# Macaron block (FFN, causal attention, FFN): fold of the q/k weights placed later, identity casts placed at once, 12 warm-up matmuls, new scheduler priorities

### Which function is being tuned?

```python
x = x + 0.5 * ffn(layernorm(x), w_gate, w_up, w_down)      # int32 weights / 127, hidden 768
x = x + attn(layernorm(x), wq, wk, wv, wo, head_dirs, scale)
x = x + 0.5 * ffn(layernorm(x), w_gate, w_up, w_down)      # the same FFN once more

def ffn(x):  return (silu(x @ wg.T) * (x @ wu.T)) @ wd.T
def attn(x): # 16 heads; q3, k3 have 3 numbers per head, v has 16
    q_on_dir = einsum('bhtd,hd->bht', q3, head_dirs)
    k_on_dir = einsum('bhtd,hd->bht', k3, head_dirs)
    scores = (q3 @ k3.T) * scale + q_on_dir[..., :, None] * k_on_dir[..., None, :]
    return (softmax(causal(scores)) @ v) @ wo
```

### Which lines change?

FOLD becomes a task that the scheduler may take only after the last product h of the first FFN's first chunk (`("HM", 0, 5)`), and then at once (rank -9999). The identity casts that stood at its end become a task of their own (ID), ready from the start at rank -8, with a semaphore of their own. The second group of warm-up matmuls has 12 instead of 6. `fills` moves into space shared with `probs`. The simulated costs of the copies, products, h_lo and maxima parts are altered, many priorities now differ by range, FFN block or head group, and all their values are new.

```diff
-WARMING = (22, 6)
+WARMING = (22, 12)
...
-RANK = {"FFN": (0.4, 201.5, 42, 319.0, 111.1), "DOWN": (-35.9, -30.1, -615.0, 80.5, 502.7), "V": (530.8, 1120.8),
-        "MX": (30.4, -148.7, -46.5), "S": (-192.7, -35.4, -211.5), "PV": (248.3, 95.4, 158.0),
...
-        "LN": (-36.0, 219.8, -470.9, -3.1, -1320.8, 377.1, 336.6), "MR": 191.4, "EX": 144.4, "SI": -375.5,
-        "HM": 451.6, "BUSY": 28, "MOST": {"MX": 4, "S": 206, "G": 8, "U": 77}, "HELD": {"MX": 167.6, "S": 333.9},
-        "LOW": 15}
+RANK = {"FFN": (-806.3, 495.2, 1, 4510.2, -43.9), "DOWN": (-837.0, 921.2, -12453.4, 254.3, 851.9),
...
+        "MX": (-1082.3, 561.1, 403.6, -24.4, 446.2, -878.4, 654.9, -642.2, -206.2, -201.8, 540.1, 929.1),
+        "S": (615.2, -466.4, 119.0, -325.7, -250.6, -1830.4, -235.5, -173.0, -590.9, 237.2, -377.5, 616.3),
+        "PV": (726.3, 1006.6, 578.0, 101.5, 4948.4, -175.2, 73.8, 851.9, 1673.3, 4871.8, -799.8, 328.6),
...
+        "LN": (-955.8, -177.1, 1711.1, -12456.7, 653.6, -300.8, -201.4), "MR": (-257.2, 694.9, 3778.5),
+        "EX": (-997.4, 680.2, 853.6), "SI": (1184.0, 1673.1, 873.4, 923.6, -887.0),
+        "HM": (1756.7, 72.8, 91.3, 376.5, 695.2), "BUSY": 40, "MOST": {"MX": 5, "S": 200, "G": 94, "U": 134},
+        "HELD": {"MX": 582.0, "S": 944.6}, "LOW": 19}
...
-        add("scalar", ("HW", *key), 520, 1.1, after=[("LW", *key)])
-        add("vector", ("XW", *key), 600, 1.2, after=[("LW", *key)])
+        add("scalar", ("HW", *key), 600, 1.1, after=[("LW", *key)])
+        add("vector", ("XW", *key), 645, 1.2, after=[("LW", *key)])
...
-    add("vector", ("FOLD",), 1800, 3, after=[("LS", 0)])
+    add("vector", ("ID",), 500, -8)
+    add("vector", ("FOLD",), 2200, -9999, after=[("LS", 0), ("ID",), ("HM", 0, MH - 1)])
...
-        product, copy, combine = 1.68 * cols + 45, 46 + 0.84 * cols, 76 + 1.04 * cols
+        product, copy, combine = 1.68 * cols + 58, 64 + 0.84 * cols, 76 + 1.04 * cols
...
+                elif kind == "ID":
                     dve.wait_ge(consts_done, 5)
-                    nc.vector.tensor_copy(ident_bf[:], ident[:]).then_inc(fold, 1)
-                    nc.vector.memset(ident_q[:], 0.0).then_inc(fold, 1)
-                    dve.wait_ge(fold, 6)
+                    nc.vector.tensor_copy(ident_bf[:], ident[:]).then_inc(idents, 1)
+                    nc.vector.memset(ident_q[:], 0.0).then_inc(idents, 1)
+                    dve.wait_ge(idents, 2)
...
-                    nc.vector.tensor_copy(*of_rows).then_inc(fold, 1)
+                    nc.vector.tensor_copy(*of_rows).then_inc(idents, 1)
...
-                        pe.wait_ge(fold, 7)
+                        pe.wait_ge(fold, 4)
...
-                        pe.wait_ge(fold, 7)
+                        pe.wait_ge(idents, 3)
```

More of the change, by code:

```diff
@@ L358, in plan @@
             if q is None:
-                add("scalar", ("XC", l, k), 46 + 0.84 * cols, 1, after=[("XT", l, k)], frees=[(("XT", l, k), None)])
+                add("scalar", ("XC", l, k), 64 + 0.84 * cols, 1, after=[("XT", l, k)], frees=[(("XT", l, k), None)])
                 continue
-            add("scalar", ("XC", l, k), 46 + 0.84 * cols, 1, after=[("XT", l, k)] + ([("U", q - 2, MH - 1)] if q >= 2 else []))
+            add("scalar", ("XC", l, k), 64 + 0.84 * cols, 1, after=[("XT", l, k)] + ([("U", q - 2, MH - 1)] if q >= 2 else []))
             add("vector", ("XL", l, k), 76 + 1.04 * cols, 1, after=[("XC", l, k)], frees=[(("XT", l, k), None)])
@@ L377, in plan @@
             was = lambda kind, k: [(kind, (n - k) // MH, (n - k) % MH)] if n >= k else []
-            add("scalar", ("SI", q, m), copy, RANK["SI"],
+            add("scalar", ("SI", q, m), copy, RANK["SI"][q],
                 after=[("G", q, m)] + begun + was("HM", 3) + ([("TB",)] if q == NQ - 1 else []),
@@ L382, in plan @@
                 add("vector", ("HA", q, m), combine, 1.5, after=[("SI", q, m)], frees=[(("G", q, m), None)])
-            add("vector", ("HM", q, m), combine, RANK["HM"], after=[("HA" if BY_TANH[q] else "SI", q, m), ("U", q, m)] +
+            add("vector", ("HM", q, m), combine, RANK["HM"][q], after=[("HA" if BY_TANH[q] else "SI", q, m), ("U", q, m)] +
                 was("HL", 3), frees=[(("U", q, m), None)])
@@ L386, in plan @@
                 after=[("HM", q, m)] + ([("D", q - 1, m, HALVES[q - 1] - 1)] if q else []))
-            add("gpsimd", ("HL", q, m), 60 + 2.25 * cols, 1, after=[("HH", q, m)])
+            add("gpsimd", ("HL", q, m), 119 + 2.27 * cols, 1, after=[("HH", q, m)])
             for h in range(HALVES[q]):
@@ L423, in plan @@
                 first = [("MP", a - 2)] if u == 0 and a >= 2 else []
-                add("tensor", ("MX", a, u, j), (rows, 55 * len(masks)), RANK["MX"][r],
+                add("tensor", ("MX", a, u, j), (rows, 55 * len(masks)), RANK["MX"][a],
                     after=[("LD", c, g, k) for k in range(2)] + [("FILL",)], banks=1)
-                add("vector", ("MR", a, u, j), 65 * len(pieces) + 1.04 * columns(pieces), RANK["MR"],
+                add("vector", ("MR", a, u, j), 65 * len(pieces) + 1.04 * columns(pieces), RANK["MR"][r],
                     after=[("MX", a, u, j)] + first, frees=[(("MX", a, u, j), None)])
@@ L430, in plan @@
             add("vector", ("MB", a), 200, 0, after=last)
-        add("gpsimd", ("MP", a), 1350, 0, after=([("MB", a)] if c else last) + ([("MT", a - 1)] if a else []))
+        add("gpsimd", ("MP", a), 1200, 0, after=([("MB", a)] if c else last) + ([("MT", a - 1)] if a else []))
         add("tensor", ("MT", a), 20 + 108 * tiles, 0, after=[("MP", a)], banks=1)
-        add("scalar", ("MC", a), 46 + 0.84 * cols, 0, after=[("MT", a)], frees=[(("MT", a), None)])
+        add("scalar", ("MC", a), 64 + 0.84 * cols, 0, after=[("MT", a)], frees=[(("MT", a), None)])
         for u, (pieces, masks) in enumerate(EXPS[r]):
@@ L439, in plan @@
             for j in range(HPG):
-                add("tensor", ("S", a, u, j), (rows, 55 * len(masks)), RANK["S"][r], after=[("MC", a)], banks=1)
-                add("scalar", ("EX", a, u, j), (1330 if n == j == 0 else 46) + 0.84 * columns(pieces), RANK["EX"],
+                add("tensor", ("S", a, u, j), (rows, 55 * len(masks)), RANK["S"][a], after=[("MC", a)], banks=1)
+                add("scalar", ("EX", a, u, j), (1330 if n == j == 0 else 64) + 0.84 * columns(pieces), RANK["EX"][r],
                     after=[("S", a, u, j), ("SI", 1, MH - 1)] + old, frees=[(("S", a, u, j), None)])
-            add("tensor", ("PV", a, u), 60 + 1.68 * columns(pieces), RANK["PV"][r],
+            add("tensor", ("PV", a, u), 60 + 1.68 * columns(pieces), RANK["PV"][a],
                 after=[("EX", a, u, HPG - 1)] + [("VC", c, h) for h in range(2)] +
@@ L446, in plan @@
         old = [b for b in range(r) if CHUNK_OF[b] != c]
-        add("scalar", ("O", a), 46 + 0.84 * cols, 0,
+        add("scalar", ("O", a), 64 + 0.84 * cols, 0,
             after=[("PV", a, len(EXPS[r]) - 1)] + [("OT", a - 2) for _ in range(1) if a >= 2])
@@ L455, in plan @@
             add("tensor", ("TO", r, k), 120 * tiles, RANK["TO"], after=[("ON", a)], banks=1)
-            add("scalar", ("TC", r, k), 46 + 0.84 * cols, 1,
+            add("scalar", ("TC", r, k), 64 + 0.84 * cols, 1,
                 after=[("TO", r, k)] + [("WO", b, HALVES[2 + b] - 1, KC - 1) for b in old], frees=[(("TO", r, k), None)])
@@ L531, in macaron @@
         on_dir_sum = sb("on_dir_sum", [P, KC, H], F32)
-        fills = sb("fills", [NCH * HEAD_ROWS, 2, P], BF16)
         ident_bf = sb("ident_bf", [P, P], BF16)
@@ L553, in macaron @@
         w_f32 = Layout(nc, lay.offset).sb("w_f32", [P, 3 * NW], F32)
+        fills = Layout(nc, lay.offset + 12 * NW).sb("fills", [NCH * HEAD_ROWS, 2, P], BF16)
         probs = sb("probs", [P, PROBS, HPG, CHUNK], F32)
-        assert 3 * NW <= PROBS * HPG * CHUNK and lay.offset <= nc.sbuf_usable_end
+        assert 3 * NW + P <= PROBS * HPG * CHUNK and lay.offset <= nc.sbuf_usable_end
         w_ints = w_f32[:, :].bitcast(I32)
@@ L582, in macaron @@
             "staging_free", "v_ones_set", "parts_cleared", "masks_cleared", "masks_done")
-        qk_cleared, fold = sems("qk_cleared", "fold")
+        qk_cleared, fold, idents = sems("qk_cleared", "fold", "idents")
         stats_done, mv_done, vareps_done, rstd_done, xn_done = sems(
```

### What did one profiled run look like?

The page is one execution under the profiler, slowest core; times in us unless marked ns, Lnnn a source line. Parts: engine busy times, 40 slices in busy tenths (PEclk is TensorE's granted clock), DMA queues, the critical chain, the costliest instruction groups (busy, mean ns, idle before and its releaser), DMA issues.

```text
span 224.1 us, 5169 instructions; the slowest of 8 cores (222.0 to 224.1 us)
## 1 busy us (share of the span) xinstructions
PE 213.5 (95%) x1906; PEld 131.3 (59%) x1906; DVE 163.1 (73%) x383; ACT 137.7 (61%) x286; POOL 57.1 (25%) x111
## 2 busy tenths in 40 slices
PE   7956999999899999999999999999999999999993
PEld 2434898879655434444455455455444455699992
DVE  3885855651799868799999999989999713266351
ACT  2463462471232878878785587859888898737440
POOL 1513481376203101101101302106601011006262
PEclk9997999999999999999999999999999999999999
DMA  6984000015235220000000000000000000000112
GB/s 132 262 231 137 0 4 0 0 27 138 78 105 164 70 95 27 0 3 3 0 3 0 3 3 3 0 0 3 0 3 0 3 4 0 3 1 3 47 47 97
DMA packets 10920, 9.51 MB, mean 42 GB/s; under 512 B 2256, under 2 KB 10896, under 8 KB 10896
## 3 DMA queue, kind: packets, MB, share of 16 engines
q1 hardware_dynamic: 10896, 9.18, 14.2%
HBM read 6.15 MB, written 3.03 MB: 41 GB/s over the span
## 4 chain that ended last, share of the span: by engine, by line
PE 87%; DMA 4%; SPq 3%; ACT 2%; issue 1%; DVE 1%; ACTq 0%
PE banks L1072 25%; PE banks L1194 16%; PE o_ps L1253 15%; PE banks L1163 11%; PE banks L1207 11%; DMA x<-x_in 4%; PE banks L1264 3%; SPq L677 2%; PE banks L1127 2%; PE banks L1227 2%; ACT probs L883 2%; PE banks L1235 1%; PE banks L1215 1%; PE banks L1218 1%; SPq L669 1%
## 5 line engine op out<-in xcount | busy, mean ns | idle before, releaser
L883 ACT ACTIVATE probs<-banks 128x512 f32<-128x512 f32 (+2 forms) x160 | 80.3, 568 | 21.4 <-PE banks L1207 11.5
L1021 DVE TENSOR_REDUCE maxima<-banks 128x1 f32<-128x512 f32 (+3 forms) x128 | 67.0, 579 | 6.0 <-PE banks L1207 5.1
L1072 PE MATMUL banks<-x_hi,w_hi 128*128 128x512 f32 (+1 forms) x120 | 42.7, 374 | 1.6 <-DVE x_lo L972 1.6
L1072 PE MATMUL banks<-x_lo,w_hi 128*128 128x512 f32 (+1 forms) x120 | 40.7, 358 | 1.9 <-issue 1.9
L777 POOL TENSOR_TENSOR h_lo<-h_sb,h_hi 128x512 fp32r<-128x512 f32 (+1 forms) x30 | 31.7, 1074 | 37.4 <-ACT h_hi L849 37.4
L1253 PE MATMUL o_ps<-probs,v_aug 128*32 128x256 f32 (+3 forms) x576 | 39.2, 385 | 0.1
L1194 PE MATMUL banks<-k_rows,q_rows 30*128 30x512 bf16 (+3 forms) x192 | 34.1, 329 | 1.0 <-ACT v_aug L865 0.8
L1021 DVE TENSOR_REDUCE maxima_own<-banks 128x1 f32<-128x256 f32 (+2 forms) x64 | 27.9, 479 | 2.7 <-PE banks L1207 2.5
L1194 PE MATMUL banks<-q_rows,k_rows 30*128 30x256 bf16 (+3 forms) x288 | 29.5, 273 | 0.0
L841 ACT ACTIVATE act_sb<-banks 128x512 f32<-128x512 f32 (+1 forms) x30 | 15.2, 513 | 23.0 <-PE banks L1072 14.4
L1072 PEld LDWEIGHTS banks<-x_hi,w_hi 128*128 128x128 f32 x120 | 23.2, 193 | 6.2 <-DVE x_lo L972 2.1
(11 more groups left out here) (86 smaller groups left out, 232.2 us busy)
## 6 DMA issues: line engine op xcount, KB each, us to landing
rows_dram<-qk_parts SPq DMA_DIRECT2D x12, 144.0 KB, 3.0
q_rows<-rows_dram SPq DMA_DIRECT2D x8, 128.0 KB
k_rows<-rows_dram SPq DMA_DIRECT2D x8, 128.0 KB
out<-x SPq DMA_DIRECT2D x4, 256.0 KB, 2.2
w_f<-w_gate SPq DMA_DIRECT2D x3, 256.0 KB, 5.7
w_f<-w_up SPq DMA_DIRECT2D x3, 256.0 KB, 6.4
w_f<-w_down SPq DMA_DIRECT2D x3, 256.0 KB, 8.2
x<-x_in SPq DMA_DIRECT2D x4, 128.0 KB, 2.8
```

Of the source, the lines that this page charges most:

```text
L883: nc.scalar.activation(probs[:, unit % PROBS, j, 0:n], bank(("S", a, u, j))[:, 0:n], ACT.Exp).then_inc(exp_done, 1)
L1021: last = nc.vector.tensor_reduce(to, bank(("MX", a, u, j))[:, o:o + n], AX_X, ALU.max)
L1072: op = nc.tensor.matmul(to, stationary, moving, start=(first and k == 0), stop=(last and k == len(ops) - 1))
```

### What were the times without the change?

| | before |
|---|---|
| median of 3 runs | 230.2 us (228.61 to 231.65) |
| the profiled execution | 225.85 us, span of its slowest core 224.1 us |
| spans of the 8 cores | 222.0 to 224.1 us, granted clock 0.992 to 1.000 |
| PE busy | 213.5 us (95% of the span), 1906 matmuls |
| DVE busy | 163.1 us (73%) |
| ACT busy | 137.7 us (61%) |
| POOL busy | 57.1 us (25%) |
| chain that ended last | PE 87%, DMA 4%, SPq 3%, ACT 2%, issue 1%, DVE 1% |

### What happened to the run time?

Faster: a run takes 1.2% less time than it did.

| | before | changed |
|---|---|---|
| median of 10 runs | 229.07 us (226.26 to 231.65) | 225.47 us (223.87 to 226.53) |
| ratio | | 0.988, 95% interval 0.983 to 0.993 |
| profiled execution, span of its slowest core | 225.85 us, 224.1 us | 224.81 us, 223.0 us |
| spans of its 8 cores | 222.0 to 224.1 us | 219.4 to 223.0 us |
| PE / DVE / ACT / POOL busy | 213.5 / 163.1 / 137.7 / 57.1 us | 214.0 / 164.5 / 138.0 / 56.8 us |

The account below looks back on a forecast made before the run. The prediction took TensorE to bound the kernel, busy 213.5 of 224.1 us. Warm-ups 0.3, fold and casts 0.2 and priorities 1.6 made 2.1 us, giving 228.1 us from 230.2, range 223.5 to 232.0.

Parts of the forecast that it names:

- The identity cast and the fold leave a stretch in which VectorE isn't what TensorE waits for: Moving the fold and the 1.27 us identity cast on VectorE frees nothing TensorE waits for; both credited with 0.2 us.
- the early place of the casts costs nothing: At the kernel's start, the casts' early place falls where VectorE waits for x; shares the 0.2 us credited with the fold.
- The twelve warm-ups: At the start, twelve end near 12.97 us, ahead of the first product at 13.10 us; credited with 0.3 us.
- The gap at the branch: TensorE's 1.94 us of idleness before products resume at 19.39 us, behind the flag's reduce; stays unless the new order mends it.
- The priorities: Over the other 200 us, better grouping of four heads' small matmuls and fewer array-use switches bring 0.5 to 1%, 1.6 us.
- The way to the other side: In attention, late VectorE maxima idle TensorE 12 times 0.5 us, about 236 us; slower by over 2% had chance 0.10.
- The change removes none of that work; it adds six warm-up matmuls and reorders the rest: Whole kernel: TensorE's 213.5 us and VectorE's attention work stay, with only six warm-up matmuls added.

### Why was the prediction right, and where it was wrong?

The prediction was 228.1 us from 230.2, 2.1 us or 0.9% less, and within 2%; measured were 225.47 us and a ratio of 0.988 (0.983 to 0.993), inside the range of 223.5 to 232.0. Direction and size hold. The terms of the sum don't all, and that the sum came out near is partly luck: one term was far too small, another isn't seen, and the largest came near for a reason that didn't hold.

The main cause of the outcome: TensorE waits less for VectorE and for the rows of q and k; its work didn't shrink (213.5 us busy before, 214.0 us after). The largest part that a run takes out by itself is that the fold of the q/k weights no longer stands in VectorE's queue ahead of the products h that empty TensorE's banks. On cores that kept their clock (at least 0.995 of full speed over the kernel) the kernel takes 219.55 us instead of 222.7. Of these 3.1 us, moving the fold and the casts alone in the old kernel brought 1.2 us (221.5 us). The new order of attention behind that brought another 0.65 us (220.85 us, from only 12 core records). The remaining 1.3 us came with the new order ahead of attention, the branch and the warm-ups together. The shares depend on the order in which they are added: taken out of the changed kernel last, the fold's place is worth 2.55 us (222.1 us). In time no part alone showed a gain: with the fold alone the ratio to before was 1.0008 (0.9938 to 1.0077, too wide to show or exclude one), with fold and attention 1.0021 (0.998 to 1.0062), with everything but the fold 1.0059 (1.0008 to 1.011), with everything 0.988.

Most of the remaining 1.3 us lies between the first down projection and the first maxima product, which have the same TensorE tasks between them in both orders. The changed kernel takes 28.75 to 28.78 us there on seven of eight cores and 29.85 us on the one that waits 1.03 us for k's rows. With only the fold and attention's order changed, all eight cores wait for those rows and take 29.49 to 30.25 us. Up to the first down projection the changed kernel's cores at full clock (27.08 to 27.46 us) are no earlier than most of those with the fold alone (26.90 to 28.06 us), so the branch and the warm-ups bring little.

- "The identity cast and the fold leave a stretch in which VectorE isn't what TensorE waits for", 0.2 us. This step failed; the term measured 1.2 us in the old order and 2.55 us in the new one, on cores at full clock. The page of before shows a core whose clock was low just then (0.78), so its TensorE was late by itself; cores at full clock have TensorE idle for 0.91 us behind the fold. With the fold put back into the changed kernel TensorE idled 2.31 us and the time went from 225.47 to 228.68 us. What the step overlooked is that the h products behind the fold in VectorE's queue empty TensorE's banks, and that the fold's instructions stretch beside GpSimd: two small multiplies took 0.33 us alone and 2.15 us next to GpSimd's subtraction h_lo.
- That the early place of the casts costs nothing was right: there they took 0.34, 0.11 and 0.22 us, and VectorE still waited 0.65 and 1.31 us for x.
- The twelve warm-ups "fill an idle 1.59 us and cost nothing": right. The 0.3 us credited to them isn't seen: the changed kernel with six took 225.47 us, and 219.45 against 219.55 us at full clock. Nor did they prevent the low clock around the branch: in the profiled executions two of eight cores had it (0.75 and 0.89 from 16.8 to 22.4 us), as two had before, and with six none did. With them 48 of 96 core records stayed at full clock, without 20 of 80.
- The gap at the branch was said to stay unless the new order mends it: it stayed, 1.81 us for 1.94, with two more products begun ahead of it.
- The priorities were given 1.6 us "from better grouping and fewer switches". The size was near (1.9 us at full clock if the fold is counted first, 0.55 us if it is counted last), the reason and the place were not. The changes between row, column and full use of the array, counted in the two orders from the first maxima product to norm 5 (counted from 0), are 249 before and 250 after. What fell is a wait, as these rows show, from 58 to 188 us of two cores at full clock, first before's core 2, then the changed kernel's core 7 (total us, times, longest):

```profile
PEld banks L1194 <- DVE maxima L1021: 4.5, 13, 0.8
PEld banks L1194 <- DVE maxima_own L1021: 2.9, 6, 0.8
```

```profile
PEld banks L1200 <- DVE maxima_own L1027: 2.5, 7, 0.8
PEld banks L1200 <- DVE maxima L1027: 2.1, 6, 0.8
```

  The weight loads of the row products wait 4.6 us for maxima instead of 7.4, while those that wait for exponentials go from 9.1 to 10.6 us. The wait goes with attention's order: with the fold alone moved it is 7.4 us, with fold and attention 4.7 us. That it makes the gain is argued and not shown. The stretch as a whole takes 132.2 to 132.9 us on the eight cores of before and 131.7 to 131.8 us on the changed kernel's five that kept their clock in it. More came ahead of attention: the first q/k product starts at 42.05 us instead of 44.36, and on seven of eight cores the first maxima product no longer waits, where on seven of eight of before it was held for 0.40 to 1.24 us, mostly by k's rows.
- The way to the other side, VectorE handing over its maxima late, didn't happen in the changed kernel, but it is real: before's attention order behind the new head, its seam repaired, had waits of 0.67, 0.50 and 0.38 us for maxima within 4 us, and took 228.26 us.
- "The change removes none of that work; it adds six warm-up matmuls and reorders the rest" left out six filler matmuls that the new schedule issues near 59 us. What they do for the time wasn't measured.

Still open: what the branch and the order of the first FFN's second chunk bring each by itself, and why cores differ in whether the clock falls at 55 to 90 us. No run took these apart.

### What carries over to other kernels?

On a program where several cores run the same code, look also at a core that kept its clock: the slowest one can hide a wait behind its own slow TensorE. A small task nobody is waiting for is dear where it stands ahead, in its engine's queue, of the one that empties the bottleneck's banks; put it where the bottleneck has a long run of ready work. And don't expect halves of two schedules to add up: the new order's first half joined to the old one's second half was slower than either kernel (230.54 us), and not much better with its seam repaired (228.26 us).

### What did the runs show of the hardware?

The fold's VectorE operations with both inputs in SBUF, and the identity casts, stretched beside GpSimd's h_lo (two SBUF inputs, 1.27 us each): two multiplies of 0.33 us became 2.15, a cast of 0.22 us became 1.31. The h products, which read one input from SBUF and one from PSUM, took 0.69 us each in either case. The Trainium skill, "SBUF — State Buffer", section "Who interferes with whom", says that a VectorE instruction with two SBUF inputs contends with a GpSimd instruction that reads SBUF, that a cast can enter a two-port mode in which one of the two engines holds the shared port pair for its whole instruction, and that an operation with at most one SBUF input outside the two-port modes stays clear of it; the traces agree, with these numbers.

The granted clock fell on some cores and not on others, and how long TensorE had waited before doesn't tell which. With the old attention behind the new first half it was 0.66 from 60 to 70 us after a wait of 1.18 us, which costs 3.4 us; with only the fold and attention's order changed it was 0.50 after 1.16 us on one core, 5.0 us. But after 1.24 us of waiting on a core of the kernel before it stayed at 1.00, and with the seam between the two halves repaired it was 0.66 to 0.69 on five cores that hadn't waited more than 0.80 us at once. One core of the changed kernel had 0.83 from 70 to 80 us with no wait over 0.25 us since 48 us. Most spells cost 1.6 to 1.8 us or a multiple of it, and in the profiled executions of all these kernels none fell between 95 and 190 us.
